# Four attention layers on one image per core: the last layer's value products of two steps placed together

**Trace summary.** How to read it: one execution, slowest core, us unless ns; L and a number is a source line. 1 busy time by engine, 2 the same in 40 slices (tenths; PEclk the granted TensorE clock), 3 DMA queues, 4 the chain that set the end, 5 groups by cost and what they waited for, 6 DMA issues and landing times.

```text
span 365.2 us, 4667 instructions; the slowest of 8 cores (359.2 to 365.2 us)
## 1 busy us (share of the span) xinstructions
PE 342.6 (94%) x1805; PEld 236.3 (65%) x1805; DVE 219.4 (60%) x362; ACT 167.9 (46%) x301; POOL 156.6 (43%) x92
## 2 busy tenths in 40 slices
PE   8799999999999999999789988779999999999994
PEld 6588888788888878887468756544445454433331
DVE  2455769753856895636974286768877867701014
ACT  1044355520534562434972315255456656678720
POOL 1010456500005564000991613565556775789920
PEclk9659999999999999999999999999999999999999
DMA  5760000000000000000000043567200000000011
GB/s 136 212 180 0 1 2 0 1 2 0 2 0 0 2 1 3 0 0 2 0 0 2 0 101 88 139 142 177 50 1 2 0 3 0 0 3 1 2 57 57
DMA packets 6438, 12.48 MB, mean 34 GB/s; under 512 B 1584, under 2 KB 1776, under 8 KB 6416
## 3 DMA queue, kind: packets, MB, share of 16 engines
q1 hardware_dynamic: 5936, 11.64, 12.2%
q0 software_dynamic: 192, 0.39, 0.4%
q10 hardware_dynamic: 288, 0.15, 0.2%
HBM read 4.80 MB, written 1.05 MB: 16 GB/s over the span
## 4 chain that ended last, share of the span: by engine, by line
PE 74%; DVE 19%; DMA 3%; ACT 2%; issue 1%; SPq 0%; ACTq 0%; DVEq 0%
PE banks L373 31%; PE banks L674 9%; PE banks L685 8%; PE banks L646 5%; PE banks L506 4%; PE banks L692 4%; DVE row_max L1115 4%; DVE half_max L1225 4%; DVE half_max L1213 4%; DMA xa<-in_x 3%; PE banks L453 2%; DVE full_max L1118 2%; PE banks L712 2%; DVE turned L1126 2%; PE banks L397 1%; PE banks L626 1%
## 5 line engine op out<-in xcount | busy, mean ns | idle before, releaser
L1213 DVE TENSOR_REDUCE half_max<-banks 128x1 f32<-128x512 f32 x96 | 59.4, 681 | 19.8 <-PE banks L646 19.8
L373 PE MATMUL banks<-turned,v_hi 128*128 128x512 f32 x192 | 60.5, 397 | 0.0
L954 POOL TENSOR_TENSOR rden<-den,neg_one 128x1 f32<-128x1 f32 x24 | 13.0, 540 | 87.3 <-ACT probs L811 87.3
L674 PE MATMUL banks<-turned 97*128 97x512 f32 x128 | 48.4, 422 | 0.3 <-ACT h L912 0.3
L956 POOL TENSOR_TENSOR probs<-probs,rden 128x1024 f32<-128x1024 f32 x24 | 45.4, 1893 | 1.9
L646 PE MATMUL banks<-turned 96*128 96x512 f32 x96 | 39.8, 418 | 2.6 <-ACT probs3b L891 1.4
L674 PEld LDWEIGHTS banks<-turned 97*128 97x128 f32 x128 | 23.2, 189 | 27.8 <-issue 11.7
L811 ACT ACTIVATE probs<-banks,bias 128x1024 f32<-128x1024 f32 x24 | 26.8, 1116 | 28.7 <-DVE bias L1119 25.1
L373 PEld LDWEIGHTS banks<-turned,v_hi 128*128 128x128 f32 x192 | 35.1, 188 | 7.4 <-issue 0.7
L1126 DVE TENSOR_TENSOR turned<-banks,turned 128x512 fp32r<-128x512 f32 x48 | 30.8, 683 | 13.4 <-ACT turned L817 13.4
L817 ACT ACTIVATE turned<-banks 128x512 fp32r<-128x512 f32 x48 | 26.4, 596 | 24.3 <-PE banks L506 24.3
(11 more groups left out here) (167 smaller groups left out, 641.7 us busy)
## 6 DMA issues: line engine op xcount, KB each, us to landing
raw<-in_w SPq DMA_DIRECT2D x4, 512.0 KB, 9.2
turned<-u_lo SPq DMA_DIRECT2D x24, 64.0 KB, 2.0
turned<-v_lo SPq DMA_DIRECT2D x12, 128.0 KB, 2.3
turned<-v_hi SPq DMA_DIRECT2D x12, 128.0 KB, 2.4
turned<-u_hi SPq DMA_DIRECT2D x18, 64.0 KB, 2.0
xa<-in_x SPq DMA_DIRECT2D x2, 512.0 KB, 7.5
out<-xa SPq DMA_DIRECT2D x4, 256.0 KB, 2.5
raw<-in_w SPq DMA_DIRECT2D x1, 768.0 KB, 11.7
```

The source lines that it names most:

```text
L373: ins = mm(dst, lhs[i], rhs[j], start=first and n == 0, stop=last and n == 2)
L674: mm(dst, stacks[g][1][0:ST + 1, jt // TCH, hd, tile(jt % TCH)], stacks[g][0][0:ST + 1, ch, hd, :], start=True, stop=True).then_inc(ring3_ ...
L1213: nc.vector.tensor_reduce(half_max[:, n % 2, m // NCH, m % NCH:m % NCH + 1], max_bank(c), AX_X, ALU.max).then_inc(max3_done, 1)
```

**Old kernel.**

- median of 3 runs: 367.19 us (366.87 to 389.39)
- the profiled execution: time, span: 366.99 us, 365.2 us
- spans of the 8 cores: 359.2 to 365.2 us
- TensorE matmul busy: 342.6 us (94%)
- VectorE busy: 219.4 us (60%)
- ScalarE busy: 167.9 us (46%)
- GpSimd busy: 156.6 us (43%)
- scores of the last layer (L674): 128 matmuls
- products for its maxima (L646): 96 matmuls

**Computes.**

```python
tokens = x.reshape(B, C, N).transpose(0, 2, 1)                 # N = 1024, C = 256
qkv = (tokens @ w_proj + b_proj).reshape(B, N, 8, 96)
q, k, v = jnp.split(qkv, 3, axis=-1)
attn = jax.nn.softmax(jnp.einsum('bihd,bjhd->bijh', q, k) * 32 ** -0.5, axis=2)
res = jnp.einsum('bijh,bjhd->bihd', attn, v).reshape(B, N, 256)
out = (res @ w_out + b_out + tokens).transpose(0, 2, 1).reshape(B, C, H, W)
```

**Modification.**

`WIDE_FROM` is 21, so `PAIRED_FROM` is 6 and `SINGLE_FROM` is 21. Up to step 6 and from step 21 on, each step does the value products of the step before it, as until now. Steps 7, 9, ..., 19 do none; steps 8, 10, ..., 20 do those of the two steps before them, one after the other. The denominators stay where they were, behind them in every even step. Scores and maxima keep their order, banks and waits.

```diff
         RING_BANK = [n % RING3 if n < four_from else (MAX_BANK, 0, 1, 2)[(n - four_from) % 4] for n in range(len(RING))]
+
+        PAIRED_FROM = NT - 2
+        SINGLE_FROM = WIDE_FROM // 2 * 2 + 1
...
                 for c in maxima[HG:]:
                     row_max3(c)
-                if s:
+                if 0 < s <= PAIRED_FROM or s >= SINGLE_FROM:
+                    weigh3(s - 1)
+                elif s and s % 2 == 0:
+                    weigh3(s - 2)
                     weigh3(s - 1)
                 for k in sum_pairs(s):
                     denominators(k)
```

**After the run.** Slower: a run takes 0.56% more time than it did.

| | before | after |
|---|---|---|
| median time | 367.19 us | 369.04 us |
| ratio, 95% interval | | 1.0056 [1.004, 1.0072] |
| span of the profiled execution | 365.2 us (core 4) | 367.1 us (core 0) |
| TensorE matmul busy | 342.6 us | 344.3 us |
| VectorE busy | 219.4 us | 219.8 us |

The kernel became 0.56% slower. That is far inside 2%, inside the range of 365.2 to 369.4 us, and clearly above the forecast of 367.2 us. Some executions of every kernel here have a lowered clock on a die and take 375 to 410 us, and the ratios leave them out.

A forecast was written before the change was run, and what follows sets the result against it. The prediction took TensorE to bound the changed stretch and summed -2.3 (switches) + 0.9 + 1.4 (VectorE) - 0.2 (ScalarE) + 0.3 (restarts) to about +0.1 us. It forecast 367.2 us, between 365.2 and 369.4 us.

The forecast's parts named there:

- No change within 2%: Whole kernel: predicted 367.2 us, with chance 0.95 for within 2%, 0.02 for faster and 0.03 for slower by over 2%.
- TensorE bounds this stretch: Steps 7 to 20: waits run through TensorE's matmuls almost without a gap, one odd and one even step taking 6.98 us.
- A change of tile shape costs 0.13 us one way and 0.20 the other: Steps 7 to 20: each pair loses one switch each way, 0.33 us; seven pairs give 2.3 us.
- Waits for VectorE's fifth maximum in six pairs: Last of eight maximum products waits until 3.85 us, TensorE ready at 3.70: 0.15 us in six pairs, 0.9 us.
- A transpose of 0.7 us ahead of the fifth maximum in two pairs: In two of the six pairs a VectorE transpose of 0.70 us stands ahead of the fifth maximum: 1.4 us more.
- The last pair: Seventh pair: ScalarE stops the bare scores about 0.4 us, where step 20 already waits about 0.6 us: -0.2 us.
- 0.3 us that the forecast had for restarts: Changed steps: restarts of matmuls behind waits should cost some 0.3 us.
- The path that was named as the strongest one to the slower side: Six pairs each stop several times, VectorE pacing their second half, every restarted matmul costing 0.2 us more: about 370 us.

**Why the prediction was right, and two terms were off.**

**The main cause.** The change puts the value products of two steps together in steps 7 to 20 of the last layer. That saves 2.1 us on TensorE, from switches between kinds of product, and gives back 3.7 us in waits for the three banks of maxima, which VectorE empties more slowly (0.61 us each) than TensorE fills them (0.47). With the new order and maxima over half the columns, the changed steps take 46.60 us, against 48.72 us for the old order with the same maxima; with full maxima the new order takes 50.31 us against 48.77. So the order by itself is 2.1 us quicker, and with VectorE at its real pace it is 1.5 us slower. The forecast had the two sides cancel, at +0.1 us. "No change within 2%" came true, but not as forecast: the kernel became 0.56% slower, clear of noise, and 369.04 us is only 0.4 us below the upper end of the range, 369.4 us.

**TensorE bounds this stretch: right.** The old order showed no gap there, and quicker maxima left its steps where they were (48.72 against 48.77 us).

**A change of tile shape costs 0.13 us one way and 0.20 the other: right in its sum.** The forecast took 0.33 us a pair. With maxima over half the columns, where nothing waits, a plain pair takes about 6.65 us instead of 6.98, just that. What makes the switch cost is not shown: scores and value products differ in the tile, 97x128 against 128x32, and also in the data type of the kernel (fp32r against fp32), and no run parts the two. By the Trainium skill, TensorEngine Tiling (Array Packing), Key Properties, changing the tiling mode, not merely the tile, drains TensorE. The trace agrees in that the switch costs time: value products in the 128x32 shape right behind others of that shape take 0.86 us, behind 97x128 scores 0.99.

**Waits for VectorE's fifth maximum in six pairs, forecast at 0.15 us each: too small.** In the plain pairs they cost 0.40 (7.05 against 6.65 us). The forecast compared the start of the waiting matmul, 3.85 us after the block, with 3.70, the end of the product ahead of it. (VectorE's fifth end came 3.08 us after its first start, not 3.10, and 0.43 + 7 x 0.47 is 3.72: small roundings.) What counts is when the waiting product ends: a matmul in a stream ends 0.23 us behind the one before, but one released from a wait takes 0.50 us from its start to its end. The sum 0.71 (VectorE's first start) + 3.08 (its fifth end) + 0.04 + 0.50 is 4.33 us, against 0.43 + 15 x 0.233 = 3.93 without a wait: 0.40. In six pairs that is 1.5 us too little, of which a fifth is covered by 0.3 us that the forecast had for restarts, without a row behind it. The 0.40 us is read from the lengths of pairs; the 0.50 and 0.23 rest on ends that the profile models. By the Trainium skill, TensorE: Matmul & The Clock Gate, Step-by-step: what each phase is for, the drain of one matmul overlaps the fill of the next, so only a stream hides it. The trace agrees in kind: 0.50 us behind a wait, 0.23 in the stream.

**A transpose of 0.7 us ahead of the fifth maximum in two pairs, 1.4 us: right, nearly.** Putting VectorE's inversion behind the fifth maximum brought steps 11 and 12 from 7.88 to 7.28 us, and steps 13 and 14 from 7.85 to 7.25 us, so the transposes cost 1.2 us. The time fell from 369.04 to 367.38 us, more than that, but its executions scatter by more than the difference. The 0.23 us that still part 7.28 from 7.05 us go with the joining of a block's maxima ahead of the fifth (0.19 us of the chain), which the forecast had not counted; the two errors cancel. (Steps 13 and 14 hold 0.20 us of another product, before as after.)

**The last pair, forecast at 0.2 us less waiting for ScalarE: too favourable.** Its four scores without maxima took 1.58 us, against 0.93 (4 x 0.233) without a wait, so they waited 0.65 us, not 0.4; before it was 0.57 (1.70 against 1.13). ScalarE's eight exponentials of this pair run without a gap from 316.60 to 320.63 us, which fits a wait for ScalarE, but no run made ScalarE quicker. Together with its switches the pair gained 0.25 us instead of 0.53. With maxima over half the columns it also takes 6.37 us, so VectorE has no part in it.

**The sum.** Forecast +0.1 us, measured +1.54 us in these steps: about +1.2 from the waits and restarts, +0.3 from the last pair. The path that was named as the strongest one to the slower side, several stops in each pair because VectorE paces its second half, is what happened, with three stops in each plain pair. The forecast had set it aside at about 370 us, and that was nearer than the forecast itself. It was a little high: the restarts don't add up, since all three follow VectorE's pace and only the last reaches the value products. A plain pair loses 0.13 us by the last product's late start (3.83 against 3.70 us) and 0.27 us by its restart (0.50 against 0.23), once.

**What to carry to other kernels.**

When two kinds of work alternate on the bounding engine, the one between is also the time in which its consumer empties the buffers; joining two blocks saves the switches but doubles the run that the buffers have to bear. Price it at the end of the last waiting instruction, with the latency of one released from a wait and with everything that the consumer does ahead of the decisive item, not with the consumer's mean load. Here VectorE was idle 2.2 us in each plain pair and still cost 0.40 us.

**What was not expected of the hardware.**

A stall of TensorE hides in its busy time: a 96x512 matmul that waited for a bank shows 0.50 us instead of 0.40, TensorE was busy 7.06 of 7.06 us in steps 7 and 8, and the view of waits had none of the three stops there. The surest signs were the distance between ends (0.34 to 0.37 us instead of 0.23) and the idle time ahead of the weight loads.

The changed steps have the same length on all eight cores, while the spans of the cores of one profiled execution differ by 6 to 7 us. The granted clock, as a share of full speed, is 1.00 on every core in the old kernel's windows from 60 to 200 us, or 0.98 on some; in its first 60 us it ranges from 0.89 to 1.00, and with 0.89 goes the longest span (core 4, 365.2 us).
